# Two first loads issued by ScalarE, folds of a cross attention in another order, and a weight split placed behind a norm, in an eight-core decoder kernel

## Chip, cores and metric

One Trainium2 chip, eight cores, one launch. The time is that of the slowest core, in microseconds of device time. Each core computes 128 of the 1024 output rows (2 batches of 512 tokens); the first layer is computed in full (its batch's 512 tokens) on each of the four cores that share a batch. No core sends anything to another.

## What is computed

Two post-norm decoder layers. Cut to the part that the change touches:

```python
x = _layernorm(x + _L0_attn_ref(x, ...))          # a_ in the kernel; X is the norm behind it
x = _layernorm(x + _L0_xattn_ref(x, ctx_768, ...)) # b_; F is the norm behind it
x = _layernorm(x + _L0_ffn_ref(x, ...))            # c_; 9 units of 512, G is the norm behind it
# then _L1_attn (d_), _L1_xattn (e_), _L1_ffn (f_)

def _L0_xattn_ref(x, context, gamma, beta, Wq, Wkv, Wo, bo, mask):
    xn = layernorm(x) * gamma + beta
    q, (k, v) = xn @ Wq, split(context @ Wkv)      # 16 heads of 64, 77 keys
    dots = where(mask, q @ k.T * 64 ** -0.5, -inf)
    return softmax(dots) @ v @ Wo + bo
```

## The kernel before

Every engine's program is written out by hand and the engines meet in semaphores; nothing is reordered by a scheduler. All matrices lie with 128 partitions; `ps` is PSUM in eight banks.

**Loads.** SyncE issues all of them in the order of `LOADS` (L263), then the nine stages `cw` of layer 0's feed forward. `ident` (64 KB, the identity for transposes) stands third and `cols` (4.5 KB, gains and biases by column) fifth. They share one semaphore (`TOGETHER`), so whoever needs one waits for both. TensorE needs them before its first transpose (L1476), ScalarE before its first eviction (L562).

**Self attention (a_).** VectorE normalizes `x` into `z` (L912) and forms `a_zo`, the difference to the other batch, in two halves (L1048). TensorE transposes both and multiplies them (L1482), ScalarE evicts (L562), VectorE finishes; `a_project` (L1506) makes the output.

**Folds of the cross attention (b_).** The weights are folded over the 77 keys: `b_from_context` (L1513) makes keys and values, four pairs of heads at a time (`k` twice, `vT` twice), L1526 transposes `wxq` (`qT` twice), L1535 multiplies query weights with keys (the 32 matmuls of `z`), L1547 makes `vo`. `B_FOLD` numbers them in their order; PSUM results and evictions are counted by `b_fold_ps` and `b_fold`. ScalarE evicts them (L578 keys, L584 `qT`, L591 values, L599 `z`, L606 `vo`). In between stands the norm X (`norm_twice`, L927): VectorE makes two inverse roots in one chain of eight small instructions, applies one into `z` (TensorE transposes this, `turn(X, z)`, ScalarE evicts 512 columns, L530), then casts the mask, then applies the other into `res`.

**Units of the cross attention.** Eight units (tile t, half of the heads). For each: scores (L1566 mask, L1569), maximum on VectorE (L1108), eight exponentials on ScalarE (L618), sum and reciprocal (L1114, L1115), weighting on GpSimd (L446), transposes (L1577), evictions (ScalarE L631, VectorE L1104), projection (L1620) and `b_add` (L1095). Beside them ScalarE rounds a stage of layer 0's feed forward weights to float16 (`high_c`, L536) and VectorE makes the low part (`split_c`, L1090); stage 5 is the last of this part (`IN_B`).

**Norm F.** After the last unit VectorE takes the statistics of tile 2, asks GpSimd for the roots of tiles 0 to 2 (L1132, `v_ready`), applies them, adds tile 3's projection (`b_add(OT)`), and norms tile 3 in the same way. Then `gap` waits for the router's logits.

## Time and profile before

| | us |
|---|---|
| median of 3 runs | 194.34 (194.05 to 195.5) |
| the profiled execution | 195.71 |
| its span on the slowest core (core 0) | 193.8 |
| spans of all cores | 191.5 to 193.8 |
| PE, DVE, ACT, POOL busy, share of the span | 90%, 72%, 69%, 28% |
| TensorE's granted clock, mean by core | 0.988 to 1.000 |

The span runs from the first to the last instruction of a core; 1.9 us lie around it. Core 0 spends 0 to 20 us in the self attention and the first folds, 20 to 57 us in the cross attention, 57 to 62 us in the norm F, 62 to 112 us in the first feed forward, where TensorE is busy throughout, and the rest in layer 1. A row's idle time in brackets is what its engine waited just before it, and for whom.

### The profile page before, as it was taken

What the parts mean: (1) busy time and instruction counts of PE and PEld (TensorE: products, weight loads), DVE (VectorE), ACT (ScalarE), POOL (GpSimd) and SP (SyncE); (2) the same over time, 40 slices, a digit from 0 to 9 for tenths busy, and PEclk for the clock granted to TensorE, in tenths of its full rate; (3) what the DMA queues carried; (4) which work ended last, traced back from release to release, by engine and by line L of the source; (5) the groups of instructions that cost most, each with busy time, mean ns of one, the idle gap of its engine ahead of it and who ended that gap; (6) DMA issues with size and microseconds to landing.
All of it is one profiled execution on the core that took longest, in us unless ns stands there. A gap on an engine that the chain in (4) does not pass through costs nothing.

```text
span 193.8 us, 5410 instructions; the slowest of 8 cores (191.5 to 193.8 us)
## 1 busy us (share of the span) xinstructions
PE 175.3 (90%) x2194; PEld 128.2 (66%) x2194; DVE 139.7 (72%) x401; ACT 133.6 (69%) x301; POOL 53.8 (28%) x54
## 2 busy tenths in 40 slices
PE   7599999898978999999999998999998888899890
PEld 2279978766864578767777945767876445559780
DVE  1938987778676697999999998999222345439872
ACT  3055989998953999998999997684545653426550
POOL 6400004324331000000060040602995535013461
PEclk9999999999999999999999999999999999999999
DMA  5799979911230003004059400000000000000000
GB/s 116 199 260 372 290 234 325 237 36 31 90 100 25 0 3 93 30 3 123 3 129 355 124 4 0 8 0 3 3 3 5 3 0 0 3 0 3 2 3 15
DMA packets 7377, 15.69 MB, mean 81 GB/s; under 512 B 1955, under 2 KB 4235, under 8 KB 7256
## 3 DMA queue, kind: packets, MB, share of 16 engines
q1 hardware_dynamic: 7352, 15.35, 26.6%
q8 instruction: 17, 0.28, 0.6%
q14 instruction: 8, 0.07, 0.1%
HBM read 15.28 MB, written 0.07 MB: 79 GB/s over the span
## 4 chain that ended last, share of the span: by engine, by line
PE 53%; DVE 18%; ACT 15%; issue 5%; DMA 3%; POOL 2%; SPq 1%; POOLq 0%; ACTq 0%; DVEq 0%
PE ps L1671 11%; PE ps L1682 10%; PE ps L1798 5%; PE ps L1465 4%; ACT arena L618 4%; DMA cols<-in_cols 3%; PE ps L1482 2%; PE ps L1569 2%; PE ps L1620 2%; ACT arena L549 2%; DVE hid L1327 2%; PE ps L2050 2%; ACT arena L542 2%; PE ps L1875 2%; POOL rt L440 2%
## 5 line engine op out<-in xcount | busy, mean ns | idle before, releaser
L1465 PE MATMUL ps<-warm 128*128 128x512 f16 (+1 forms) x135 | 33.8, 392 | 1.2 <-DVE warm L1031 1.2
L440 POOL TENSOR_TENSOR rt<-rt,minus_half 128x1 f32<-128x1 f32 (+3 forms) x12 | 11.0, 916 | 72.3 <-DVE rt L1182 37.3
L1682 PEld LDWEIGHTS ps<-cwf,arena 128*128 128x128 f16 x432 | 24.8, 98 | 1.9
L1682 PE MATMUL ps<-cwf,arena 128*128 128x128 f16 x432 | 25.4, 219 | 0.0
L663 ACT ACTIVATE hid<-ps,fb 128x512 f32<-128x512 f32 x36 | 24.0, 690 | 2.0 <-PE ps L1671 1.8
L1166 DVE SCALAR_TENSOR_TENSOR arena<-hid,arena 128x512 f16<-128x512 f32 x36 | 23.1, 686 | 2.9 <-ACT arena L668 2.9
L1671 PE MATMUL ps<-arena,cwf 128*128 128x512 f16 x108 | 24.8, 379 | 0.0
L1465 PEld LDWEIGHTS ps<-warm 128*128 128x128 f16 x135 | 13.3, 103 | 14.3 <-issue 2.8
L668 ACT ACTIVATE arena<-hid 128x512 f16<-128x512 f32 x36 | 21.8, 637 | 0.0
L446 POOL TENSOR_TENSOR arena<-arena,sm 128x616 f32<-128x616 f32 (+1 forms) x8 | 9.5, 1189 | 36.3 <-DVE sm L1115 36.3
L1671 PEld LDWEIGHTS ps<-arena,cwf 128*128 128x128 f16 x108 | 10.3, 99 | 11.2 <-ACT arena L646 0.2
L618 ACT ACTIVATE arena<-ps,sm 128x77 f32<-128x77 f32 x64 | 15.0, 399 | 0.5 <-DVE sm L1108 0.5
L502 POOL TENSOR_TENSOR arena<-arena 128x1152 f16<-128x1152 f32 x5 | 11.8, 2376 | 3.6 <-ACT arena L549 3.6
L2050 PE MATMUL ps<-hid,arena 128*128 128x128 f16 x162 | 10.5, 219 | 1.1 <-DVE hid L1433 1.1
L1156 DVE SCALAR_TENSOR_TENSOR pre<-ps,comb,pre 128x128 f32<-128x128 f32 x36 | 10.6, 342 | 0.4 <-PE ps L2064 0.2
L1620 PE MATMUL ps<-arena 128*128 128x128 f32 (+1 forms) x80 | 10.3, 277 | 0.5 <-DVE arena L1104 0.5
L1569 PE MATMUL ps<-arena,xT 128*128 128x308 f32 x32 | 10.6, 421 | 0.0
L1372 DVE TENSOR_TENSOR arena<-ps,arena 128x64 f32<-128x64 f32 x14 | 3.1, 225 | 10.4 <-PE ps L1875 10.4
L1620 PEld LDWEIGHTS ps<-arena 128*128 128x128 f32 (+1 forms) x80 | 9.7, 191 | 1.3 <-DVE arena L1104 0.9
L2050 PEld LDWEIGHTS ps<-hid,arena 128*128 128x128 f16 x162 | 9.4, 98 | 1.7 <-DVE hid L1433 1.5
L542 ACT ACTIVATE arena<-arena 128x1152 f16<-128x1152 f32 x9 | 10.4, 1157 | 0.0
L516 POOL TENSOR_TENSOR hid<-hid 128x384 f16<-128x384 f32 x8 | 7.2, 915 | 9.1 <-ACT hid L825 9.1
(294 smaller groups left out, 356.3 us busy)
## 6 DMA issues: line engine op xcount, KB each, us to landing
arena<-in_fw SPq DMA_DIRECT2D x9, 576.0 KB, 4.6
arena<-in_cw SPq DMA_DIRECT2D x5, 512.0 KB, 19.9
hid<-in_cw SPq DMA_DIRECT2D x4, 512.0 KB, 10.1
wx<-in_wxkv SPq DMA_DIRECT2D x1, 768.0 KB, 9.6
tabs<-in_tabs SPq DMA_DIRECT2D x1, 764.0 KB, 18.8
wx<-in_wxq SPq DMA_DIRECT2D x1, 512.0 KB, 10.4
wx<-in_wxo SPq DMA_DIRECT2D x1, 512.0 KB, 8.9
rows<-in_rows SPq DMA_DIRECT2D x1, 452.0 KB, 16.3
```

The costliest lines, as they stand in the source:

```text
L440: nc.gpsimd.tensor_tensor(y, v, minus_half[0:rows, 0:1].to_broadcast([rows, n]), ALU.pow).then_inc(s("v_root"), 1)
L542: nc.scalar.activation(fw[:, 0, e, :], f_stage[:, e % FSLOTS, :], ACT.Copy, scale=WS).then_inc(s("f_whigh"), 1)
L618: ins = nc.scalar.activation(unit(u)[:, j, :], score_ps(u)[:, j // UC, j % UC, :], ACT.Exp, bias=per_head(u, B_MAX)[:, j:j + 1])
L663: nc.scalar.activation(hid[:, g % 2, c, :], ps[:, c, :], ACT.Gelu_apprx_tanh, bias=fb1[:, g, c:c + 1], scale=1.0 / (XS * WS)).then_inc(s(" ...
L668: nc.scalar.activation(hp[:, g % 2, 0, c - 1, :], hid[:, g % 2, c - 1, :], ACT.Copy, scale=HS).then_inc(s("c_high"), 1)
L1166: nc.vector.scalar_tensor_tensor(hp[:, g % 2, 1, c, :], hid[:, g % 2, c, :], HS, hp[:, g % 2, 0, c, :], ALU.mult, ALU.subtract).then_inc(s ...
L1465: mm(ps[:, bank, at:at + w], warm[:, 0:128], warm[:, 0:w], start=start, stop=True, skip_group_check=not start)
L1569: ins = mm(ps[:, bank, 0:UC * CTX], xT[:, 128 * t:128 * t + 128], b_z[:, o:o + UC * CTX], start=False, stop=True, skip_group_check=True)
L1620: ins = mm(ps[:, Y_BANK[t], 0:128], b_pT[0:w, k, :], b_vo[0:w, k, :], start=(k == 0), stop=(k == XK - 1))
L1671: ins = mm(ps[:, c, :], cw[:, p, g, 128 * c:128 * c + 128], xs[:, q, :], start=(i == 0), stop=(i == 2))
L1682: ins = mm(out, hp[:, g % 2, p, c, 128 * t:128 * t + 128], cw[:, q, g, F0 + D * c:F0 + D * c + D], start=(first and i == 0), stop=(c == C0 ...
L2050: ins = mm(ps[:, 2 + 2 * (g % 2) + up, P * c:P * c + P], fw[:, p, g, o:o + P], f_xs[:, q, :], start=(i == 0 and c == 0), stop=(i == 2), sk ...
```

## The change

1. `ident` and `cols` leave SyncE's list; ScalarE issues both as its first two instructions, ahead of its table load.
2. `norm_twice`: the root for the set that is transposed (`z`) is made by GpSimd; VectorE's chain makes the other set's alone, 4 columns wide, and applies `z` after five of its eight instructions.
3. TensorE's folds go `k0, qT, k1, z0, vT0, z1` where they went `k0, k1, qT, vT0, z0, z1`; the last values (`vT1`) go behind the scores of unit 0 instead of ahead of them. ScalarE's evictions go `k0, qT, k1, z`, then `xT` in two halves, then both values.
4. The transposed x goes in two halves of 256 columns through two banks; units 0 to 3 need only the first.
5. VectorE: `split_c(5)` goes from unit 7's place to behind the norm F; statistics and root request of tiles 0 to 2 go ahead of the last copy L1104.
6. GpSimd's `memset(d_L)`, after a root of the norm G, waits until `z` of that norm is written. ScalarE's wait before the feed forward is for the split of stage 3 instead of stage 5.

```diff
-                 ("ident", ident[:, :], a["ident"]),
                  ("wa", wa[:, :, :], a["wa"]),
-                 ("cols", cols[:, :], a["cols"]),
+        BY_ACT = [("ident", ident[:, :], a["ident"]),
+                  ("cols", cols[:, :], a["cols"])]
...
+            root(HT, rt[:, 0, HT:2 * HT], rt[:, 2, HT:2 * HT])
             for u in range(UNITS - 1):
                 weigh(u)
...
             root(HT, rt[:, 0, HT:2 * HT], rt[:, 2, HT:2 * HT])
+            pool.wait_ge(s("z_ready"), TILES_BEFORE[G] + HT)
             nc.gpsimd.memset(d_L, 0.0)
...
+            for name, dst, src in BY_ACT:
+                act.dma_start(dst, src).then_inc(loaded(name), 16)
             act.wait_ge(s("w_scale"), 1)
...
-            b_values(0)
             for g in range(4):
                 b_keys(g)
...
-            turn(X, "x_g", "x_b")
+            act.wait_ge(s("turned"), X)
+            nc.scalar.activation(xT[:, 0:2 * P], ps[:, X_HALF_BANK, 0:2 * P], ACT.Identity, scale=col("x_g"),
+                                 bias=col("x_b")).then_inc(s("xT_ready"), 1)
+            act.wait_ge(s("turned"), X + 1)
+            nc.scalar.activation(xT[:, 2 * P:S], ps[:, TURN_BANK[X], 0:2 * P], ACT.Identity, scale=col("x_g"),
+                                 bias=col("x_b")).then_inc(s("xT_ready"), 1)
+            b_values(0)
             b_values(1)
             high_c(0)
...
-                nc.vector.tensor_scalar(v[:, 0:HT], bn2[:, 0:HT, 1], EPS, None, ALU.add)
-                link(nc.vector.tensor_scalar(v[:, HT:2 * HT], bn2[:, 0:HT, 1], 1.0 + EPS, EPS * EPS, ALU.mult, ALU.add))
-                inv_sqrt(v, y, w)
+                nc.vector.tensor_scalar(v[:, HT:2 * HT], bn2[:, 0:HT, 1], 1.0 + EPS, EPS * EPS, ALU.mult, ALU.add).then_inc(
+                    s("v_ready"), 1)
+                roots[0] += 1
+                link(nc.vector.tensor_scalar(v[:, 0:HT], bn2[:, 0:HT, 1], EPS, None, ALU.add))
+                inv_sqrt(v[:, 0:HT], y[:, 0:HT], w[:, 0:HT], turned_set)
...
-                    split_c(IN_B - 1)
                 if u >= 2 and u % 2 == 0:
                     b_add(t - 1)
-                if u >= 2 and u % 2 == 1:
+                if u == UNITS - 2:
+
+                    dve.wait_ge(s("b_yadd"), OT)
+                    link(stats(pre, OT - 1, OT))
+                    means(0, OT)
+                    nc.vector.tensor_scalar(rt[:, 0, 0:OT], bn2[:, 0:OT, 1], EPS, None, ALU.add).then_inc(
+                        s("v_ready"), 1)
+                    roots[0] += 1
+                if u >= 2 and u % 2 == 1 and t < OT:
...
+            dve.wait_ge(s("v_root"), roots[0])
+            apply(pre, res, rt[:, 2, 0:OT], 0, OT, tell=True)
             b_add(OT)
...
+            split_c(IN_B - 1)
             need(dve, "tabs")
             gap(6)
...
             b_scores(0)
+            b_from_context(1, XI, 7)
```

ScalarE's first instructions, before:

```order
L553 ACT_TABLE_LOAD
L553 ACTIVATE unused<-wscale 128x1
L562 ACTIVATE xT<-ps,cols 128x256 x2
```

and with the change:

```order
L561 DMA ident<-in_ident 128x128
L561 DMA cols<-in_cols 128x9
L557 ACT_TABLE_LOAD
L557 ACTIVATE unused<-wscale 128x1
L568 ACTIVATE xT<-ps,cols 128x256 x2
```

Two issues now stand ahead of the table load; everything else of the start stands as it did.

TensorE from the projection's last half to the scores of unit 1, before (L1513 folds of the context, L1526 `qT`, L1535 `z`, L1459 the transposes of x, L1566 and L1569 the scores):

```order
L1513 MATMUL ps<-ctxT,wx 128x77 x4
L1526 MATMUL ps<-ident,wx 128x128 x8
L1513 MATMUL ps<-ctxT,wx 128x77 x4
L1535 MATMUL ps<-arena 128x77 x16
L1459 MATMUL ps<-ident,z 128x128 x4
L1513 MATMUL ps<-ctxT,wx 128x77 x4
L1566 MATMUL ps<-mask_b,ident_b 128x308
L1569 MATMUL ps<-arena,xT 128x308
L1566 MATMUL ps<-mask_b,ident_b 128x308
L1569 MATMUL ps<-arena,xT 128x308
```

With the change (L1552 `qT`, L1540 the context, L1561 `z`, L1580 the transposes, L1600 and L1603 the scores):

```order
L1552 MATMUL ps<-ident,wx 128x128 x8
L1540 MATMUL ps<-ctxT,wx 128x77 x4
L1561 MATMUL ps<-arena 128x77 x8
L1540 MATMUL ps<-ctxT,wx 128x77 x4
L1561 MATMUL ps<-arena 128x77 x8
L1580 MATMUL ps<-ident,z 128x128 x4
L1600 MATMUL ps<-mask_b,ident_b 128x308
L1603 MATMUL ps<-arena,xT 128x308
L1600 MATMUL ps<-mask_b,ident_b 128x308
L1603 MATMUL ps<-arena,xT 128x308
L1540 MATMUL ps<-ctxT,wx 128x77 x4
```

The first values stand between the two halves of `z`, the last ones behind the scores of unit 0.

ScalarE from the keys to the first exponentials (L618), before:

```order
L578 ACTIVATE arena<-ps 64x308 x4
L584 ACTIVATE arena<-ps 128x512 x2
L591 ACTIVATE arena<-ps 64x4x77 x2
L599 ACTIVATE arena<-ps 128x4x77 x4
L530 ACTIVATE xT<-ps,cols 128x512
L591 ACTIVATE arena<-ps 64x4x77 x2
L536 ACTIVATE cwf<-hid 128x1024
L618 ACTIVATE arena<-ps,sm 128x77 x8
```

With the change (L584 keys, L592 `qT`, L609 `z`, L632 and L635 the halves of x, L601 both values, L540 `high_c`, L627 the exponentials):

```order
L584 ACTIVATE arena<-ps 64x308 x2
L592 ACTIVATE arena<-ps 128x512 x2
L584 ACTIVATE arena<-ps 64x308 x2
L609 ACTIVATE arena<-ps 128x4x77 x4
L632 ACTIVATE xT<-ps,cols 128x256
L635 ACTIVATE xT<-ps,cols 128x256
L601 ACTIVATE arena<-ps 64x4x77 x4
L540 ACTIVATE cwf<-hid 128x1024
L627 ACTIVATE arena<-ps,sm 128x77 x8
```

All four evictions of values now stand between x and the exponentials of unit 0, where two stood.

VectorE at the end of the cross attention, from the weighting of the last unit's half, before (L1090 the split, L1104 the copy, L1132 the request for the roots, L912 their use):

```order
L1120 TENSOR_TENSOR arena<-arena,sm 128x308
L1090 SCALAR_TENSOR_TENSOR cwf<-arena,cwf 128x1024
L902 BN_STATS bn<-pre 128x6
L1095 TENSOR_TENSOR pre<-ps,pre 128x128
L1104 COPY arena<-ps 128x512
L902 BN_STATS bn<-pre 128x6
L907 BN_AGGR bn<-bn 128x2 x3
L1132 TENSOR_SCALAR rt<-bn 128x3
L912 TENSOR_SCALAR res<-pre,bn,rt 128x128 x3
L1095 TENSOR_TENSOR pre<-ps,pre 128x128
```

With the change (L1151 the request, L1125 the copy, L927 the use; L1111, the split, comes 8 rows behind the last of these):

```order
L1141 TENSOR_TENSOR arena<-arena,sm 128x308
L917 BN_STATS bn<-pre 128x6
L1116 TENSOR_TENSOR pre<-ps,pre 128x128
L917 BN_STATS bn<-pre 128x6
L922 BN_AGGR bn<-bn 128x2 x3
L1151 TENSOR_SCALAR rt<-bn 128x3
L1125 COPY arena<-ps 128x512
L927 TENSOR_SCALAR res<-pre,bn,rt 128x128 x3
L1116 TENSOR_TENSOR pre<-ps,pre 128x128
```

The split has left, and the copy stands behind the request.

## Rows read from the trace of the kernel before

**Rows 1.** The view of the cores: span and granted clock of core 6.

```profile
core 6: 192.6 us, clock 0.988
```

**Rows 2.** ScalarE's busy time by stretch, core 0: stretch, length, busy (instructions), PEclk, DMA share, GB/s.

```profile
26.50:43.00 16.50, 16.16 (x52) 1.00 0.72 218
```

**Rows 3.** Instructions in order of time, core 0, start of the kernel: start, length, engine, line.

```profile
9.49 0.66 PE L1476 MATMUL ps<-ident,z 128*128 128x128 f32 x4 [2.32 <-DMA cols<-in_cols]
...
10.18 0.43 DVE L1048 TENSOR_TENSOR arena<-z,arena 128x256 f32<-128x256 f32 x1
...
14.48 0.38 ACT L562 ACTIVATE arena<-ps 128x256 f32<-128x256 f32 x1 [1.46 <-PE ps L1482]
```

**Rows 4.** The same view of core 6.

```profile
10.28 0.43 DVE L1048 TENSOR_TENSOR arena<-z,arena 128x256 f32<-128x256 f32 x1
...
13.39 0.38 ACT L562 ACTIVATE arena<-ps 128x256 f32<-128x256 f32 x1 [1.68 <-PE ps L1482]
```

**Rows 5.** The same view: the first use of x, on core 2 and on core 7.

```profile
3.85 0.87 DVE L902 BATCH_NORM_STATS2 bn<-res 128x6 f32<-128x128 f32 x4 [2.71 <-DMA res<-in_x]
...
4.63 0.87 DVE L902 BATCH_NORM_STATS2 bn<-res 128x6 f32<-128x128 f32 x4 [3.50 <-DMA res<-in_x]
```

**Rows 6.** The page's part 6: the load of cols, KB, us from issue to landing.

```profile
cols<-in_cols SPq DMA_DIRECT2D x1, 4.5 KB, 6.7
```

**Rows 7.** In order of time, core 0, VectorE: norm X, then norm G.

```profile
21.52 1.12 DVE L912 TENSOR_SCALAR z<-pre,bn,rt 128x128 f32<-128x128 f32 x4
...
114.10 0.17 DVE L1240 TENSOR_SCALAR rt<-bn 128x4 f32<-128x4 f32 x1
...
115.48 1.52 DVE L912 TENSOR_SCALAR z<-pre,bn,rt 128x128 f32<-128x128 f32 x4
```

**Rows 8.** In order of time, core 0, TensorE: folds and first scores.

```profile
20.70 2.01 PE L1535 MATMUL ps<-arena 64*128 64x77 f32 x32
...
23.14 1.01 PE L1513 MATMUL ps<-ctxT,wx 96*128 96x77 f32 x8
24.21 0.31 PE L1566 MATMUL ps<-mask_b,ident_b 128*128 128x308 bf16 x1
...
25.52 0.30 PE L1566 MATMUL ps<-mask_b,ident_b 128*128 128x308 bf16 x1
```

**Rows 9.** In order of time, core 0, ScalarE: folds to the second `high_c`.

```profile
21.85 1.64 ACT L599 ACTIVATE arena<-ps 128x308 f32<-128x308 f32 x4
...
24.19 0.86 ACT L591 ACTIVATE arena<-ps 64x308 f32<-64x308 f32 x2
25.07 1.06 ACT L536 ACTIVATE cwf<-hid 128x1024 f16<-128x1024 f32 x1
26.63 1.83 ACT L618 ACTIVATE arena<-ps,sm 128x77 f32<-128x77 f32 x8 [0.50 <-DVE sm L1108]
28.59 0.60 ACT L606 ACTIVATE arena<-ps 128x512 f32<-128x512 f32 x1
```

**Rows 10.** In order of time, core 0, VectorE: end of the cross attention.

```profile
53.55 1.72 DVE L1090 SCALAR_TENSOR_TENSOR cwf<-arena,cwf 128x1024 f16<-128x1024 f32 x1
...
55.59 0.67 DVE L1104 COPY arena<-ps 128x512 f32<-128x512 f32 x1
...
56.85 0.17 DVE L1132 TENSOR_SCALAR rt<-bn 128x3 f32<-128x3 f32 x1
...
58.76 0.28 DVE L1095 TENSOR_TENSOR pre<-ps,pre 128x128 f32<-128x128 f32 x1
```

**Rows 11.** In order of time, core 0, TensorE: a whole projection, then the last one's first part.

```profile
36.86 2.39 PE L1620 MATMUL ps<-arena 128*128 128x128 f32 x20
...
54.96 1.06 PE L1620 MATMUL ps<-arena 128*128 128x128 f32 x8
```

**Rows 12.** In order of time, core 0, VectorE: an undisturbed split, and the router's first row.

```profile
45.29 1.22 DVE L1090 SCALAR_TENSOR_TENSOR cwf<-arena,cwf 128x1024 f16<-128x1024 f32 x1
...
64.04 0.19 DVE L989 TENSOR_TENSOR sm<-ps,rows 128x32 f32<-128x32 f32 x1 [1.64 <-PE ps L1640]
```

More of the change, by code:

```diff
@@ L55 @@
 XZ = XW + 2 * CTX - P
-B_FOLD = {"k": (1, 2), "qT": (3, 4), "vT": (5, 10), "z": (6, 7, 8, 9), "vo": (11, 12, 13)}
+B_FOLD_PS = {"k": (1, 4), "qT": (2, 3), "vT": (7, 10), "z": (5, 6, 8, 9), "vo": (11, 12, 13)}
+B_FOLD = {"k": (1, 4), "qT": (2, 3), "z": (5, 6, 7, 8), "vT": (9, 10), "vo": (11, 12, 13)}
 KQ = HT + 1
@@ L307, in need @@
                     eng.wait_ge(loaded(n), 16 * len(TOGETHER.get(n, (n,))))
-        X, F, G, EX, H = range(5)
+        X, F, G, EX, H = range(1, 6)
         A_HALVES = [(h, slice(2 * P * h, 2 * P * h + 2 * P), range(2 * h, 2 * h + 2), 4 * h) for h in range(2)]
@@ L315, in program @@
         OWN_BANK = 5
+        X_HALF_BANK = 5
         NI = UNITS + LAG
@@ L573, in _, with b_keys_of @@
             act.wait_ge(s("b_zero"), 1)
-            for g in range(2):
-                act.wait_ge(s("b_fold_ps"), B_FOLD["k"][g])
+            def b_keys_of(g):
+                act.wait_ge(s("b_fold_ps"), B_FOLD_PS["k"][g])
                 for k in range(2):
@@ L596, in b_keys @@
             def b_keys(g):
[L597 removed]
+                act.wait_ge(s("b_fold_ps"), B_FOLD_PS["z"][g])
                 half, k = divmod(g, 2)
@@ L651, in _ @@
             need(act, "fb1")
-            c_done(act, IN_B - 1)
+            c_done(act, 3)
             for g in range(NE):
@@ L929, in norm_twice, with turned_set @@
                 v, w, y = (rt[:, k, 0:2 * HT] for k in range(3))
-                nc.vector.tensor_scalar(v[:, 0:HT], bn2[:, 0:HT, 1], EPS, None, ALU.add)
-                link(nc.vector.tensor_scalar(v[:, HT:2 * HT], bn2[:, 0:HT, 1], 1.0 + EPS, EPS * EPS, ALU.mult, ALU.add))
-                inv_sqrt(v, y, w)
-                apply(src, dst2, y[:, HT:2 * HT], tell=True)
-                if between:
-                    between()
+                def turned_set():
+                    dve.wait_ge(s("v_root"), roots[0])
+                    apply(src, dst2, y[:, HT:2 * HT], tell=True)
+                    if between:
+                        between()
+                nc.vector.tensor_scalar(v[:, HT:2 * HT], bn2[:, 0:HT, 1], 1.0 + EPS, EPS * EPS, ALU.mult, ALU.add).then_inc(
[3 more added lines that the diff above has]
+                inv_sqrt(v[:, 0:HT], y[:, 0:HT], w[:, 0:HT], turned_set)
                 link(apply(src, dst, y))
@@ L1122, in _ @@
                                             ALU.mult).then_inc(s("b_prob_dve"), 1)
-                    split_c(IN_B - 1)
                 if u >= 2 and u % 2 == 0:
                     b_add(t - 1)
-                if u >= 2 and u % 2 == 1:
-                    dve.wait_ge(s("b_yadd"), t)
-                    ins = stats(pre, t - 1, t)
-            link(ins)
-            means(0, OT)
-            apply(pre, res, root(rt[:, 2, 0:OT], nc.vector.tensor_scalar(rt[:, 0, 0:OT], bn2[:, 0:OT, 1], EPS, None,
-                                                                         ALU.add)), 0, OT, tell=True)
+                if u == UNITS - 2:
[6 more added lines that the diff above has]
+                if u >= 2 and u % 2 == 1 and t < OT:
+                    dve.wait_ge(s("b_yadd"), t)
+                    stats(pre, t - 1, t)
+            dve.wait_ge(s("v_root"), roots[0])
+            apply(pre, res, rt[:, 2, 0:OT], 0, OT, tell=True)
             b_add(OT)
@@ L1538, in _ @@
                             ins.then_inc(s("b_fold_ps"), 1)
+                if g == 0:
+                    b_from_context(0, XI, 4)
             def b_out_values(g):
@@ L1548, in b_out_values @@
                 ins.then_inc(s("b_fold_ps"), 1)
-            turn(X, z)
-            b_from_context(1, XI, 7)
-            pe.wait_ge(s("xT_ready"), X + 1)
+            for n in range(HT):
+                pe.wait_ge(s("z_ready"), TILES_BEFORE[X] + n + 1)
+                ins = nc.tensor.transpose(ps[:, (X_HALF_BANK, TURN_BANK[X])[n // 2], P * (n % 2):P * (n % 2) + P],
+                                          z[:, n, :], ident[:, :])
+                if n % 2 == 1:
+                    ins.then_inc(s("turned"), 1)
             def b_scores(u):
@@ L1561, in b_scores @@
                     pe.wait_ge(s("b_fold"), B_FOLD["z"][3])
+                    pe.wait_ge(s("xT_ready"), X)
+                if u == 4:
+                    pe.wait_ge(s("xT_ready"), X + 1)
                 for b in range(2):
```

14 lines of the change are left out of this document (7 added, 7 removed).

## The prediction, made before the change was run

> **What bounds the kernel now.** I read the view of the cores first. Core 0 is the slowest with 193.8 us; core 6 follows with 192.6 us [rows 1]. A change of the start is worth only what it takes from the slowest core before the next one is the slowest. Then I followed the chain of waits. Its first long piece is the landing of cols: on core 0 TensorE stands idle for 2.32 us and begins its transposes at 9.49 us [rows 3]. From there the chain stays on TensorE to the first scores, then alternates between ScalarE and TensorE through the units, since ScalarE is busy for 16.16 of 16.50 us there [rows 2]; near the end of the cross attention VectorE carries it, with a split of 1.72 us in the middle [rows 10]. The feed forward behind it is TensorE's throughout and layer 1 is one rigid chain. So the change can be worth something at three places, and all later work moves by the sum.
>
> **The loads.** ScalarE's only work at that time is a table load, and nothing needs ScalarE before the first transposes are done, so two issues ahead of it are free. How soon a load issued by ScalarE lands, no row shows. The nearest is cols on SyncE's queue, 6.7 us from issue [rows 6]; even that, from an issue at about 1.2 us, is 7.9 us, before TensorE can do much. What is late next is VectorE's second half of a_zo. On core 6 TensorE waited for it, not for cols: from its start at 10.28 us to ScalarE's next eviction at 13.39 us there are 3.11 us [rows 4]. On core 0 the same distance is 14.48 - 10.18 = 4.30 us [rows 3]. So core 0 can win 4.30 - 3.11 = 1.19 us and core 6 nothing; both then have a span of 192.6 us. That is the upper end of this term.
>
> The lower end: ident and cols now travel beside x, and every step of VectorE's start hangs on x. By the Trainium skill (DMA: Bandwidth & Descriptors, section Issuing engines are not separate DMA queues) loads issued by several engines run on the same 16 DMA engines and interleave, so issuing from ScalarE saves only issue time. That speaks against the change; by it the 1.19 us would be cut by whatever x loses. No row shows the two side by side. The price of x being late is bounded by the spread of its landing over the cores now, 4.63 - 3.85 = 0.78 us [rows 5]; below, zero. I take 0.3, nearer to zero, as the two loads are 68 KB against 256 KB of x. The term for the profiled execution is -1.19 + 0.3 = **-0.9** us.
>
> **The folds.** I set the row times of core 0 against the new order and leave the shift of the start out. TensorE does the same work up to the end of the second half of z, so it ends at 22.71 as before [rows 8]. Now ScalarE: its last two z evictions wait for that, 2 x 0.41 us (a quarter of 1.64 each [rows 9]), to 23.6; the first half of x, 0.4, to 24.0. The scores of unit 0 start at about 24.1, where they started at 24.21 [rows 8]: nothing is gained, since what is saved by half an eviction is lost by z being evicted late. GpSimd's root may let VectorE apply z a little earlier: from the request to the apply there are 115.48 - 114.10 = 1.38 us in the norm G, where the same code stands already [rows 7]. But z is complete at 21.52 + 1.12 = 22.64 even now [rows 7], and TensorE reaches the transposes at 22.71. So it gains nothing; if the root were late, the first half of x would still be covered for about 0.5 us by ScalarE's z evictions.
>
> What follows is late. The last values run on TensorE behind the scores of unit 0: 24.1 + 1.3 (the scores of a unit, 25.52 - 24.21 [rows 8]) + 0.9 (a group of L1513, whose row has 1.01 with the latency of its last matmul [rows 8]) = 26.3. ScalarE stands in order before them: half of x, values 0, to 25.3; it waits a microsecond for values 1 and evicts them, 0.86, to 27.2; `high_c(0)` 1.06, to 28.26; only then the exponentials of unit 0. They began at 26.63 [rows 9]. They take about 1.8, so the `vo` eviction behind them starts at 30.07 instead of 28.59 [rows 9], where TensorE's `vo` had set the time. That is 30.07 - 28.59 = **+1.48** us. ScalarE is full from there [rows 2], so it is not won back. VectorE's `split_c(0)` waits for the same `high_c(0)`, with the maximum of unit 1 and the sum of unit 0 queued behind it and GpSimd and TensorE behind those; this comes to the same 1.5 us, not more. Were there slack after all, this term would be 0, its lower bound.
>
> **The end of the cross attention.** Before, the split began at 53.55, and from its end (55.27) to the end of the root request (57.02) VectorE needed 1.75, the copy's 0.6 among it [rows 10]. Without the split and with the copy last, the request is out at 53.6 + 1.15 = 54.75 and the copy ends at about 55.5. TensorE began the first part of the last projection at 54.96 [rows 11]; the copy is now there before this part ends, so the projection runs through like the one of 2.39 us [rows 11], to 57.35. GpSimd's root runs beside it, and the apply is over by 56.7. So the last `b_add` starts at 57.4 instead of 58.76 [rows 10]: **-1.35** us. If TensorE paused between its parts as before, it would be -0.7; if the whole 1.72 came off, -1.7. Behind it everything (statistics, root, apply, transpose) follows in the old distances.
>
> The split itself now stands where VectorE waits 1.64 us for the logits [rows 12]. Undisturbed it takes 1.22 us [rows 12] and fits. The 1.72 us of rows 10 would miss by 0.1; at that time GpSimd was weighting. The Trainium skill (SBUF — State Buffer, section Who interferes with whom) says that a VectorE instruction with two SBUF inputs contends with GpSimd instructions that read SBUF. The trace agrees, 1.72 against 1.22; GpSimd has nothing to do in the new place, so the cost is zero by the rule as by the row. The load of the second `fw` stage is issued some 7 us later behind this split; its user stands 20 us later.
>
> **The rest.** GpSimd's delayed memset makes the 1.52 us apply of the norm G [rows 7] more like 1.12, but the chain there runs through ScalarE's rounding of the weights, which keeps the eviction waiting anyhow: nothing.
>
> **Sum.** -0.9 + 1.48 - 1.35 = -0.8 us for the profiled execution: 195.71 to 194.9. That execution lies 1.4 us above the median of the runs shown, 194.34. If its excess is just the late cols of core 0, an ordinary run has none of the 1.19 to win and comes to +0.3 + 1.48 - 1.35 = +0.4 us; if it is what profiling adds, the ordinary run wins all, -0.8. I take three quarters of the 1.19: -0.9 + 0.3 + 0.1 = -0.5, so **193.8 us**. Its own range is 193.0 to 194.7.
>
> **The rivals.**
> A. ScalarE's lateness is absorbed: unit 0 starts late but the units behind have room. For it: the exponentials now wait 0.50 us for the maximum [rows 9], and TensorE and VectorE have gaps in the units. Against it: 16.16 of 16.50 us. It gives 193.8 - 1.48 = 192.3 us.
> B. Slower: ident and cols beside x delay x. Place: VectorE's first instruction; price: up to 0.78 us, and the late cols of core 0 was an accident of one execution, so nothing is won. It gives 194.34 + 0.78 + 0.13 = 195.2 us. It decides from a delay of 0.4 us on, when an ordinary run is no faster than before. This is also what the cited rule on queues would do here.
> C. The split's gain is not there: TensorE waits for something else in the last projection (the weighting of unit 7, the third eviction). The projection's start at 54.96 is set by unit 7's weighting, which stays. It gives 193.8 + 1.35 = 195.1 us.
> D. The reordering does what it is for and the first scores start a good half microsecond earlier, with ScalarE waiting less than I think: 193.0 us, inside the own range.
>
> **Numbers.** Chances: forecast with D 0.60, A 0.17, B 0.13, C 0.10. The range takes in A, B and C in part: 192.1 to 195.2. One per cent, 1.9 us, is about what a measurement of this kernel can tell from no change: faster means under 192.4, which is the better half of A and a little of the forecast's tail, 0.14; slower means over 196.3, the far tail of B and C, 0.04; the same 0.82.
>
> **What would show it.** In the profile of the changed kernel: TensorE's first transposes released by VectorE's z, not a DMA, near 7.6 us; the distance from the last L1048 to the eviction 3.1 us on every core; x's first use 0 to 0.8 us later; ScalarE with two waits of about 1 us, ahead of the third z eviction and ahead of the last values, and the first exponentials 4.1 us behind the start of the first scores (2.4 before); the last projection unbroken, and a wait for the roots of under 0.3 us; the split 1.22 us long with some wait left behind it. The prediction is wrong if the exponentials start less than 3 us behind the scores, if the units' distances shrink behind unit 0, or if the slowest core's start depends on another load.

## The result, and the profile after

| | before | after |
|---|---|---|
| median, us | 194.23 (194.05 to 195.5, 4 runs) | 197.82 (196.78 to 198.62, 4 runs) |
| ratio to before | | 1.0154 (1.0092 to 1.0216) |
| the profiled execution | 195.71 | 197.38 |
| spans of the cores | 191.5 to 193.8 | 190.6 to 195.6 |

The kernel became slower by 1.5%, where a gain of half a microsecond was forecast; 197.82 us lies above the range of 192.1 to 195.2. Ratios here and below are taken over the fast executions alone, while the medians also hold a few slow ones (the longest took 216.4 us, with cores at a granted clock of 0.81), so the two can differ by up to half a per cent. The view of the cores after the change shows where (it answers to [rows 1]):

```profile
core 0: 190.6 us, clock 0.996
core 1: 195.1 us, clock 0.985
core 2: 195.6 us, clock 0.981
...
core 7: 195.4 us, clock 0.986
```

Cores 0, 3, 4, 5 and 6 end at 190.6 to 191.8 us. Four of them are 0.5 to 3.2 us ahead of their own spans before; core 4, with 191.8 against 191.5, is not. Three cores are 3.3 to 5.0 us behind these five, and one slow core is enough. The chain of waits in the profile of core 2, with each item's share of the span, names what it hangs on; where `cols` was, there is now `x_oth`, the other batch's x:

```profile
PE ps L1706 11%; PE ps L1717 10%; PE ps L1492 7%; PE ps L1833 5%; ACT arena L627 4%; DMA arena<-in_x_oth 3%; PE ps L1654 3%; PE ps L1509 3%; ACT cwf L540 2%; PE ps L1540 2%; ACT arena L553 2%; PE ps L1910 2%; PE ps L2085 2%; ACT arena L546 2%; PE ps L1603 2%
```

**The start.** In order of time, core 2 (answers to [rows 3, 5]; L917 is the old L902, L1503 the old L1476, L1069 the old L1048, L627 the old L618):

```profile
4.64 0.87 DVE L917 BATCH_NORM_STATS2 bn<-res 128x6 f32<-128x128 f32 x4 [3.51 <-DMA res<-in_x]
...
8.06 0.87 DVE L917 BATCH_NORM_STATS2 bn<-arena 128x6 f32<-128x128 f32 x4 [1.94 <-DMA arena<-in_x_oth]
...
9.46 1.11 DVE L927 TENSOR_SCALAR z<-res,bn,rt 128x128 f32<-128x128 f32 x4
...
9.95 1.11 PE L1503 MATMUL ps<-ident,z 128*128 128x128 f32 x4 [3.60 <-DVE z L927]
...
12.46 0.42 DVE L1069 TENSOR_TENSOR arena<-z,arena 128x256 f32<-128x256 f32 x1
```

The same view of core 0, where nothing is late:

```profile
4.05 0.87 DVE L917 BATCH_NORM_STATS2 bn<-res 128x6 f32<-128x128 f32 x4 [2.92 <-DMA res<-in_x]
...
5.45 0.87 DVE L917 BATCH_NORM_STATS2 bn<-arena 128x6 f32<-128x128 f32 x4
...
7.33 1.01 PE L1503 MATMUL ps<-ident,z 128*128 128x128 f32 x4 [0.52 <-DVE z L927]
...
9.84 0.42 DVE L1069 TENSOR_TENSOR arena<-z,arena 128x256 f32<-128x256 f32 x1
...
12.95 0.38 ACT L568 ACTIVATE arena<-ps 128x256 f32<-128x256 f32 x1 [1.68 <-PE ps L1509]
```

On core 0 the step did what it is for: TensorE begins at 7.33 us instead of 9.49, and from the last a_zo to ScalarE's eviction there are 12.95 - 9.84 = 3.11 us. On core 2 VectorE, which works in order, has the statistics of `x_oth` ahead of the apply that writes `z`; `x_oth` comes late, so z is late too and TensorE stands idle for 3.60 us. The landings of core 7, the latest (loads with their KB and the us from issue to landing):

```profile
res<-in_x SPq DMA_DIRECT2D x1, 256.0 KB, 4.4
arena<-in_x_oth SPq DMA_DIRECT2D x1, 256.0 KB, 8.0
wa<-in_wa SPq DMA_DIRECT2D x1, 256.0 KB, 9.6
ident<-in_ident ACTq DMA_DIRECT2D x1, 64.0 KB, 3.7
cols<-in_cols ACTq DMA_DIRECT2D x1, 4.5 KB, 7.8
```

`x_oth` landed 3.5 to 5.3 us from its issue on all cores before; now 3.7 to 5.4 on five cores and 7.4, 6.8 and 8.0 on cores 1, 2 and 7. What changed around it is in SyncE's queue. Core 7 before:

```profile
1.23 0.49 SPq L406 DMA_DIRECT2D arena<-in_x_oth  x1
...
2.31 0.43 SPq L406 DMA_DIRECT2D wa<-in_wa  x1
...
4.20 0.42 SPq L406 DMA_DIRECT2D wx<-in_wxkv  x1
```

and core 7 after:

```profile
1.23 0.49 SPq L408 DMA_DIRECT2D arena<-in_x_oth  x1
1.77 0.49 SPq L408 DMA_DIRECT2D wa<-in_wa  x1
...
3.25 1.07 SPq L408 DMA_DIRECT2D wx<-in_wxkv  x1
```

`wa` (256 KB) is issued 0.54 us earlier and `wxkv` (768 KB) 0.95 us earlier, while `x_oth` is issued when it always was. All of them travel on the same DMA engines: from 4 to 7 us these were busy for 0.47 of the time on core 7 before and 0.97 after. A busy queue alone isn't enough, though. On core 5, where `x_oth` was not late, the share after is 0.83.

**The clock.** On the three late cores the granted clock falls behind the idle time. Core 2 by stretch (stretch, length, busy of PE, PEld, DVE, ACT, POOL, granted clock, DMA share, GB/s):

```profile
9.00:10.00 1.00, 0.05 (x1) 0.08 (x1) 0.97 (x8) 0.00 (x0) 0.37 (x1) 1.00 0.92 251
11.00:12.00 1.00, 1.00 (x4) 0.63 (x3) 0.90 (x4) 0.66 (x2) 0.00 (x0) 0.50 1.00 299
13.00:14.00 1.00, 1.00 (x4) 0.71 (x4) 0.00 (x0) 0.70 (x2) 0.00 (x0) 0.50 0.99 367
15.00:16.00 1.00, 1.00 (x7) 0.80 (x6) 0.42 (x1) 0.00 (x0) 0.00 (x0) 1.00 1.04 397
```

The granted clock is 0.50 from 11 to 14 us, its lower level of 1.2 GHz, just when the self attention starts. From the last a_zo to the first exponentials there are 18.4 to 18.5 us on these three cores and 17.4 on the other five: 1.0 to 1.1 us more.

**The folds.** Core 2, folds to the first exponentials (answers to [rows 8, 9]; L1561 z, L1540 keys and values, L609 eviction of z, L632 and L635 the halves of x, L601 eviction of values):

```profile
24.03 1.12 PE L1561 MATMUL ps<-arena 64*128 64x77 f32 x16
...
25.18 0.75 ACT L609 ACTIVATE arena<-ps 128x308 f32<-128x308 f32 x2 [1.35 <-PE ps L1561]
...
26.53 0.29 PE L1600 MATMUL ps<-mask_b,ident_b 128*128 128x308 bf16 x1 [0.79 <-ACT xT L632]
...
28.88 0.86 ACT L601 ACTIVATE arena<-ps 64x308 f32<-64x308 f32 x2 [1.31 <-PE ps L1540]
...
29.76 1.06 ACT L540 ACTIVATE cwf<-hid 128x1024 f16<-128x1024 f32 x1
...
30.84 1.83 ACT L627 ACTIVATE arena<-ps,sm 128x77 f32<-128x77 f32 x8
```

The exponentials begin 30.84 - 26.53 = 4.31 us behind the start of the scores, where they began 26.63 - 24.21 = 2.42 behind it [rows 8, 9].

**The end of the cross attention.** Core 2 (answers to [rows 10 to 12]; L1151 root request, L1125 copy, L1116 `b_add`, L1111 split, L1010 router's first row):

```profile
58.80 0.17 DVE L1151 TENSOR_SCALAR rt<-bn 128x3 f32<-128x3 f32 x1
...
59.01 0.69 DVE L1125 COPY arena<-ps 128x512 f32<-128x512 f32 x1
59.02 2.40 PE L1654 MATMUL ps<-arena 128*128 128x128 f32 x20
...
59.94 0.86 DVE L927 TENSOR_SCALAR res<-pre,bn,rt 128x128 f32<-128x128 f32 x3 [0.24 <-POOL rt L442]
61.46 0.29 DVE L1116 TENSOR_TENSOR pre<-ps,pre 128x128 f32<-128x128 f32 x1 [0.66 <-PE ps L1654]
...
65.15 1.23 DVE L1111 SCALAR_TENSOR_TENSOR cwf<-arena,cwf 128x1024 f16<-128x1024 f32 x1
...
66.72 0.19 DVE L1010 TENSOR_TENSOR sm<-ps,rows 128x32 f32<-128x32 f32 x1 [0.35 <-PE ps L1675]
```

**The last output.** The store of the result, from issue to landing, on core 0 before and on core 2 after:

```profile
out_x<-res SPq DMA_DIRECT2D x1, 64.0 KB, 2.2
```

```profile
out_x<-res SPq DMA_DIRECT2D x1, 64.0 KB, 1.6
```

It takes 1.8 to 2.2 us on the eight cores before and 1.5 to 1.6 after. From its issue to the end of the span there are 2.43 us before and 1.94 after, on the mean of the cores. So 0.5 us is won at the very end.

**The sum.** Three distances split the stretch up to the first feed forward. "First exps" is from the start of the last a_zo to the first exponentials, "units" from there to the end of the last ones, "end" from there to the first gelu:

| | last a_zo | first exps | units | end | rest | span |
|---|---|---|---|---|---|---|
| before, core 0 | 10.18 | 16.45 | 25.43 | 10.53 | 131.2 | 193.8 |
| after, core 2 | 12.46 | 18.38 | 25.28 | 9.18 | 130.3 | 195.6 |
| difference | +2.28 | +1.93 | -0.15 | -1.35 | -0.9 | +1.8 |

The +1.93 is 2.1 us of the folds and 1.0 us of the clock, less the 1.18 us of the late `cols`. On the two cores of before that waited least for `cols` (3 and 6) "first exps" is 15.27, on the five undisturbed cores of after 17.38 or 17.39. The "rest" is 129.6 to 131.2 us on the cores before and 128.8 to 130.3 after: it differs as much between cores of one kernel, but its lower end has moved, by the faster store.

### The profile page after: what moved, and what is told of

Same layout as the page of the kernel before. It is cut to its first block, busy times and chain, and to the rows that moved or that the text cites. A ratio compares the mean times of both kernels' runs of the same rounds, so it can differ in the third digit from the quotient of the medians.

```text
span 195.6 us, 5415 instructions; the slowest of 8 cores (190.6 to 195.6 us)
## 1 busy us (share of the span) xinstructions
PE 177.2 (91%) x2194; PEld 130.0 (66%) x2194; DVE 139.4 (71%) x401; ACT 134.1 (69%) x302; POOL 55.0 (28%) x55
## 4 chain that ended last, share of the span: by engine, by line
PE 59%; ACT 17%; DVE 12%; issue 4%; DMA 3%; POOL 2%; POOLq 0%; SPq 0%; ACTq 0%; DVEq 0%
PE ps L1706 11%; PE ps L1717 10%; PE ps L1492 7%; PE ps L1833 5%; ACT arena L627 4%; DMA arena<-in_x_oth 3%; PE ps L1654 3%; PE ps L1509 3%; ACT cwf L540 2%; PE ps L1540 2%; ACT arena L553 2%; PE ps L1910 2%; PE ps L2085 2%; ACT arena L546 2%; PE ps L1603 2%
## 5 line engine op out<-in xcount | busy, mean ns | idle before, releaser
L1492 PE MATMUL ps<-warm 128*128 128x512 f16 (+1 forms) x135 | 34.7, 399 | 1.2 <-DVE warm L1052 1.2
L442 POOL TENSOR_TENSOR rt<-rt,minus_half 128x1 f32<-128x1 f32 (+3 forms) x13 | 12.0, 922 | 83.7 <-DVE rt L1209 37.3
L627 ACT ACTIVATE arena<-ps,sm 128x77 f32<-128x77 f32 x64 | 14.9, 388 | 0.0
L1603 PE MATMUL ps<-arena,xT 128*128 128x308 f32 x32 | 10.7, 421 | 0.0
```

The lines of the kernel that those rows point to most:

```text
L442: nc.gpsimd.tensor_tensor(y, v, minus_half[0:rows, 0:1].to_broadcast([rows, n]), ALU.pow).then_inc(s("v_root"), 1)
L627: ins = nc.scalar.activation(unit(u)[:, j, :], score_ps(u)[:, j // UC, j % UC, :], ACT.Exp, bias=per_head(u, B_MAX)[:, j:j + 1])
L1492: mm(ps[:, bank, at:at + w], warm[:, 0:128], warm[:, 0:w], start=start, stop=True, skip_group_check=not start)
L1603: ins = mm(ps[:, bank, 0:UC * CTX], xT[:, 128 * t:128 * t + 128], b_z[:, o:o + UC * CTX], start=False, stop=True, skip_group_check=True)
```

## Experiments

Ratios are to the kernel before, with their 95% intervals. Two theories stood against each other from the start: the **loads** on ScalarE's queue make the kernel slower (L), or the **folds** do (R). Within L: L1, two queues side by side are what delays `x_oth`; L2, it is SyncE's later loads, which move up as two issues leave its queue. L2a blames `wa` among these, L2b the larger `wxkv`.

### One part alone

**1. The changed kernel with its two loads back in SyncE's list.**

```diff
+                 ("ident", ident[:, :], a["ident"]),
                  ("wa", wa[:, :, :], a["wa"]),
+                 ("cols", cols[:, :], a["cols"]),
...
-            for name, dst, src in BY_ACT:
-                act.dma_start(dst, src).then_inc(loaded(name), 16)
```

> The changed kernel with ident and cols back in SyncE's list; all its other edits stay. Theory L (the loads cost, the rest is about even): no core's first use of x_oth later than 6.6 us, TensorE's granted clock 1.00 from 10 to 20 us on every core, and a time of 193.5 us: before's 194.2, +0.6 for the folds (last a_zo to first gelu, 51.87 against 51.25 us on cores that VectorE holds), -1.35 for the end of the cross attention. Rival R (the new fold order is what costs, through ScalarE's lateness): it stays at 197 us.

194.52 us, ratio 0.9978 (0.9947 to 1.0009). `x_oth` is used by 6.21 us on every core, the granted clock is 1.00 from 10 to 20 us everywhere. All the slowness is gone with the loads. What is left of the change is worth nothing measurable: "first exps" is 17.39 at least, "end" 9.17 or 9.18.

**2. The kernel before with the two loads issued by ScalarE, nothing else.** The diff is item 1 of the change.

> The kernel before with only ident and cols issued by ScalarE. Theory L: on one to three cores x_oth is first used at 8 us or later, TensorE stands idle some 3.6 us before its first transposes, its clock from 10 to 20 us is 0.83 there, and the time is that of the changed kernel or a little more, 197 to 198.5 us. Rival R: 193.5 to 194.5 us.

197.68 us, ratio 1.0138 (1.0062 to 1.0213, 4 runs): as much as the whole change costs, from this one edit. The cores that are late are others, 3 and 7 above all:

```profile
core 3: 195.9 us, clock 0.980
...
core 7: 197.1 us, clock 0.976
```

On core 7 the first use of `x_oth`:

```profile
8.21 0.87 DVE L904 BATCH_NORM_STATS2 bn<-arena 128x6 f32<-128x128 f32 x4 [2.17 <-DMA arena<-in_x_oth]
```

Two more cores use it at 7.11 and 7.18 us and keep the clock; their "first exps" is the undisturbed 15.27.

**3. The end of the cross attention alone** (item 5 and the last sentence of item 6; the diff shows the split's move only).

```diff
-                    split_c(IN_B - 1)
...
+            split_c(IN_B - 1)
             need(dve, "tabs")
```

> The kernel before with only the split of stage 5 behind the norm F, the root request ahead of the last copy, and ScalarE's wait for stage 3 in place of 5. Both theories: the distance from the end of the last exponentials to the first gelu goes from 10.53 to 9.18 us, as it is in the changed kernel, and nothing else changes: 194.2 - 1.35 = 192.9 us.

193.01 us, ratio 0.9921 (0.988 to 0.9962); "end" is 9.17 or 9.18 on all eight cores, 10.52 or 10.53 before. This is the one part that was shown to pay by itself.

### What delays `x_oth`

**4. The slots kept.** The loads of experiment 2, and SyncE still issues two loads of the same sizes, into tiles that nobody reads, where `ident` and `cols` stood.

```diff
+                 ("ident2", ident2[:, :], a["ident"]),
                  ("wa", wa[:, :, :], a["wa"]),
+                 ("cols2", cols2[:, :], a["cols"]),
```

> As e2_loads_alone, but SyncE still issues two loads of the same size at the old places (into tiles that nobody reads), so its later loads start no earlier than before. Within theory L this tells two causes apart. Theory L1 (the loads on ScalarE's queue travel beside x and x_oth and hold up their last packets): as e2, x_oth at 7 us or later on some core and 197 us or more. Theory L2 (wa, wxkv and the others, issued about 1 us earlier once the two slots are gone, are what x_oth collides with): x_oth at 6.6 us at the latest, and 193.5 to 194.5 us.

196.07 us, ratio 1.0024 (0.998 to 1.0069). The median lies above the 193.5 to 194.5 us of L2 and below the 197 of L1, so the time alone doesn't decide. The profiled execution does: more bytes are under way than in experiment 2 and two queues are in use, yet `x_oth` lands within 5.3 us on every core, and the first gelu starts by 62.1 us, where the latest of before was at 62.65. What makes this execution long (194.3 us on core 1) lies behind that point, where the kernel's program is the old one; it was not traced further. L1 falls. The price of the bytes beside x is to be seen here too: x is first used at 4.49 to 5.02 us, 0.6 later than before on the mean.

**5. `wa` behind x.** Experiment 2, and SyncE waits for x to land before it issues `wa`.

```diff
             for name, dst, src in LOADS:
+                if name == "wa":
+                    need(sp, "x")
                 sp.dma_start(dst, src).then_inc(loaded(name), 16)
```

> The kernel before with ident and cols issued by ScalarE, and with one wait put into SyncE's queue: the load of wa and all behind it are issued only once x has landed (about 3.5 to 4 us into the span). Theory L2 (the late x_oth comes from SyncE's further loads, which move up about 1 us when two issues leave its queue): x_oth keeps the DMA engines to itself but for ident and cols; VectorE uses it first by 6.3 us on every core, TensorE's granted clock is 1.00 from 10 to 20 us on all of them, from the last a_zo to the first exponentials there are 15.3 us everywhere, and the time is that of before or up to 0.5 us less, 194.0 to 194.8 us. Theory L1 (two queues side by side are themselves what delays x_oth): one to three cores still use x_oth first at 7 us or later, and the time is 197 us or more, as with the two loads moved alone. If wa itself or wxkv then comes too late, TensorE waits for it ahead of its first projection and the distance from the last a_zo to the first exponentials grows on every core alike: the milestones tell it.

194.72 us, ratio 0.9989 (0.9951 to 1.0027). Core 7:

```profile
4.30 0.34 SPq L408 DMA_DIRECT2D wa<-in_wa  x1
...
6.70 0.87 DVE L906 BATCH_NORM_STATS2 bn<-arena 128x6 f32<-128x128 f32 x4 [0.90 <-DMA arena<-in_x_oth]
```

That first use at 6.70 us is the latest of the eight, 0.4 us over the 6.3 that L2 asked for; core 1 is at 6.55 and the others at 5.42 to 5.85. The clock stays at 1.00 from 10 to 20 us, and "first exps" is 15.27 on seven cores and 15.37 on one: `wa` 2 us later than before costs nothing. The outcome is the one that L2 asked for, and L1's 197 us is not.

**6. Which of the moved loads.** First: experiment 2 with `wa` in its old place in time (the small `head8` ahead of it), `wxkv` two slots early.

```diff
-                 ("wa", wa[:, :, :], a["wa"]),
                  ("head8", tabs[:, 0:P], a["tabs"][:, 0:P]),
+                 ("wa", wa[:, :, :], a["wa"]),
```

> e2_loads_alone with head8 (64 KB) and wa (256 KB) swapped in SyncE's list. wa is then issued at 2.3 us, as in the kernel before, wxkv and the rest still about 1 us earlier. Theory L2a (a 256 KB load directly behind x_oth is what holds it up): x_oth at 6.6 us at the latest, 194 to 195 us. Theory L2b (it is the 768 KB of wxkv, issued at 3.3 instead of 4.2 us): x_oth still at 7 us or later on some core, 196.5 us or more.

Second: only `ident` goes to ScalarE, `cols` stays behind `wa`; so `wa` is as close behind `x_oth` as in the changed kernel, and `wxkv` comes one slot early.

```diff
-                 ("ident", ident[:, :], a["ident"]),
                  ("wa", wa[:, :, :], a["wa"]),
                  ("cols", cols[:, :], a["cols"]),
...
+        BY_ACT = [("ident", ident[:, :], a["ident"])]
```

> The kernel before with ident alone issued by ScalarE; cols stays on SyncE behind wa. SyncE's issues from wa on move up by one slot, about half a microsecond, where both loads moved make it one for wa and two for what follows. Theory L2 with wa itself as the culprit (L2a): wa is as close behind x_oth as in the changed kernel, so one or two cores still use x_oth at 7 us or later and lose the clock; 196 to 197.7 us. L2b (the later 768 KB of wxkv): it comes up by one slot instead of two, the lateness is half as frequent, 195 to 196.5 us. L1 (two queues side by side): as bad as both moved, 197 us or more, as ident is 64 of the 68 KB.

The times are 195.53 and 195.06 us, the ratios 1.003 (0.9989 to 1.0071) and 1.0035 (1.0001 to 1.0069). In the profiled execution of the first, one core of eight was still late (`x_oth` used at 8.0 us, clock 0.83 from 10 to 20 us); in the second none, the latest use is at 6.43 us. Neither load alone, moved as far as in the change, gives its 1.5%; with both it appears. Neither L2a nor L2b holds by itself, and how much is issued close behind `x_oth` seems to count; no run varies the amount alone. Why it strikes some cores and not others, and other ones in each execution, stays open.

A profile is one execution, and lateness is a matter of chance from core to core. The spans of all cores are known for every run, so late cores can be counted. Cores with a span of 194.5 us or more, in the executions below 205 us:

| | late cores |
|---|---|
| before, in all groups of runs | 10 of 680 |
| after | 6 of 32 |
| experiment 2 (both loads on ScalarE) | 7 of 32 |
| experiment 8 (the same, longer warming) | 14 of 80 |
| experiment 6, `wa` in its old place | 2 of 80 |
| experiment 6, `ident` alone | 1 of 80 |
| experiment 4 (slots kept) | 1 of 72 |
| experiment 5 (`wa` behind x) | 1 of 80 |
| experiment 1 (loads back on SyncE) | 0 of 80 |
| experiment 7 (after, `wa` behind x) | 0 of 72 |

One core in five or six is late where both loads have left SyncE's queue and nothing holds the next ones back, and about one in seventy or fewer elsewhere, where a low clock later in the program can also carry a core over the mark. This carries L2 further than the single profiles do.

**7. The whole changed kernel, with `wa` behind x.** The edit of experiment 5, on the kernel after.

> The changed kernel, whole, with one wait added: SyncE issues wa and what follows only once x has landed. Theory L2 (the slowness of the changed kernel is SyncE's moved-up loads and nothing else of the change): x_oth is used by 6.7 us on every core, the granted clock is 1.00 from 10 to 20 us on all of them, from the last a_zo to the first exponentials there are 17.4 us on every core (the folds' cost of 2.1 us remains), from the last exponentials to the first gelu 9.2 us; the spans lie within 190.5 and 193 us, and the time is 194.0 to 194.8 us, like the changed kernel with its loads on SyncE (ratio 0.998). Rival: the folds' order or the later bytes keep a part of the lateness in the whole kernel, 196 us or more.

194.69 us, ratio 1.0013 (0.9978 to 1.0048), spans 191.0 to 193.1. `x_oth` is used by 6.39 us on every core, "first exps" is 17.38 or 17.39 and "end" 9.17 or 9.18 on all of them. One wait in SyncE's queue takes the slowness away, with ScalarE's loads in place, and leaves the folds' cost and the end's gain where they were.

### The clock

**8. Warming for longer.** Experiment 2 with 27 instead of 17 warming matmuls ahead of TensorE's first transposes.

```diff
-W = (17, 2, 4, 5, 3, 18, 4, 1, 19, 3, 3, 12, 8, 3, 17, 3, 0, 5, 2, 0, 3, 2, 4, 2, 2, 6)
+W = (27, 2, 4, 5, 3, 18, 4, 1, 19, 3, 3, 12, 8, 3, 17, 3, 0, 5, 2, 0, 3, 2, 4, 2, 2, 6)
```

> e2_loads_alone with 27 instead of 17 warming matmuls at the start, so that TensorE is busy until about 9.4 us. The late x_oth stays. If the granted clock of 0.83 from 10 to 20 us comes from the idle stretch before the first transposes, it is 1.00 here even on a core whose x_oth is late, and such a core has 15.3 us from the last a_zo to the first exponentials where it had 15.8 to 16.0; undisturbed cores lose at most what the longer warming delays their first transposes by. The time stays at 196 to 198 us, since the landing itself is the larger part. The rival, that the clock falls for another reason there, keeps 0.83.

197.61 us, ratio 1.0083 (1.004 to 1.0127). `x_oth` is late on four cores in the profiled execution, which with 198.68 us is one of the longest of the ten. Cores 0, 2 and 4 (8.11, 7.92 and 7.58 us) keep the clock, core 6 (8.96) loses it. Without the longer warming all six cores that used `x_oth` at 8.0 us or later lost it (three in the changed kernel, two in experiment 2, one in experiment 6); here core 0, which stands idle for no time ahead of its transposes, keeps it. This points to the idle time. First transposes of cores 2 and 6:

```profile
9.80 1.01 PE L1478 MATMUL ps<-ident,z 128*128 128x128 f32 x4 [0.78 <-DVE z L914]
```

```profile
10.85 1.01 PE L1478 MATMUL ps<-ident,z 128*128 128x128 f32 x4 [1.84 <-DVE z L914]
```

"First exps" is 15.27 on the three and 16.26 on core 6: the clock's part is 1.0 us here as well. In the kernel before, core 2 stood idle for 2.34 us ahead of the same transposes, for `cols`, and kept 1.00. In experiment 2, core 7 lost it behind 2.44 us. So its length isn't all that counts, and what else does stays open. The longer warming has a price of its own: on cores 3 and 5, where `x_oth` is in time, TensorE reaches its transposes only at 9.06 and 9.87 us, and "first exps" is 16.04 and 16.11.

### The folds

**9. The last values back ahead of the first scores.** Experiment 1 with one pair of lines exchanged.

```diff
-            b_scores(0)
             b_from_context(1, XI, 7)
+            b_scores(0)
```

> e1_after_loads_sync with the last values back ahead of the scores of unit 0 on TensorE; ScalarE's order stays. Theory V (ScalarE waits for the last values behind the scores, 1.3 us, with all later work queued behind): that wait is gone, the distance from the last a_zo to the first exponentials falls from 17.39 to about 16.2 us, and the time from 194.5 to about 193.4. Rival: TensorE gives the 0.85 us back ahead of the scores and the units start no earlier: 17.4 us, 194.5.

194.46 us, ratio 0.9944 (0.9907 to 0.998). "First exps" is 16.10 on core 7, which `cols` held up least, where it was 17.39. On the others `cols` still delays it, to between 16.28 and 17.14. Core 2, scores, `high_c` and exponentials:

```profile
23.36 0.29 PE L1598 MATMUL ps<-mask_b,ident_b 128*128 128x308 bf16 x1
...
25.31 1.06 ACT L540 ACTIVATE cwf<-hid 128x1024 f16<-128x1024 f32 x1
...
26.39 1.84 ACT L625 ACTIVATE arena<-ps,sm 128x77 f32<-128x77 f32 x8
```

26.39 - 23.36 = 3.03 us from scores to exponentials instead of 4.31, here and on core 7. The place of the last values is worth 17.39 - 16.10 = 1.3 us. The other 16.10 - 15.27 = 0.8 us belongs to the rest of the order (z evicted late, both values behind x).

### A better version

**10. The end alone, and `cols` directly behind `ident` on SyncE's queue** (ahead of `wa`; no load by ScalarE).

```diff
                  ("ident", ident[:, :], a["ident"]),
-                 ("wa", wa[:, :, :], a["wa"]),
                  ("cols", cols[:, :], a["cols"]),
+                 ("wa", wa[:, :, :], a["wa"]),
```

> e3_split_alone with one more edit: in SyncE's list cols stands directly behind ident, ahead of wa; ScalarE issues nothing. If the only thing that the change could win at the start is the wait for cols, this wins it: cols lands by 6.5 us on all cores, the distance from the last a_zo to the first exponentials is 15.27 us on every core (15.27 to 16.4 in e3), x stays where it is, and the time is 0.3 to 0.8 us under e3's 193.0. The rival, that wa now pushed back by cols, or x_oth with small packets close behind, costs as much: no gain, or a core with x_oth at 7 us.

**11. The end alone, and `ident` by ScalarE.**

> The last kernel with the change's end of the cross attention (split behind the norm, copy last) added. The end of the cross attention is worth -1.35 us on every core whatever the start does (measured so in the run with that part alone), so this is 1.3 us under the kernel with ident alone on ScalarE: 193.7 to 196.3 us by the theories there. It is the last candidate for a better version than the two kernels; if it lies above 193.0 us, loading by ScalarE has nothing to give to this kernel in any form tried.

192.82 us, ratio 0.9885 (0.9832 to 0.9938), and 193.07 us, 0.9906 (0.9874 to 0.9937). Both are faster than the kernels before and after, and neither can be told from the end alone (0.9921, 0.988 to 0.9962). In experiment 10 `cols` lands 4.6 to 5.6 us from its issue, but "first exps" is 15.27 to 16.09 and not 15.27 everywhere, so TensorE still waits for it on some cores. The gain is that of the end; the place of the loads adds nothing that these runs can show.

## Why the prediction was wrong

**The loads: wrong, and this decided the case.** The forecast priced the step at -1.19 us for the late `cols` and +0.3 us for x. Both were right as far as they went. The late `cols` had cost core 0 of before 1.18 us of "first exps" (16.45 against 15.27), and it is gone; x is first used at 4.05 to 5.13 us, on the mean 4.53 against 4.19, that is +0.34; TensorE's first transposes are released by z and no longer by a DMA; the distance of 3.11 us from a_zo to the eviction, expected on every core, is there on core 0, while core 2 needs 16.56 - 12.46 = 4.10 at its lower clock. The step that failed is the sentence that what is late next is the second half of a_zo, with x as the only load that could lose, by 0.78 us at most. SyncE's own queue was left out: two issues fewer ahead of `wa` move `wa` up by 0.54 us and `wxkv` by 0.95, and they share the DMA engines with `x_oth`. `x_oth` was first used at 8.06 to 9.28 us on three cores, and the whole slowness came with the two loads alone (1.0138). Experiments 4, 5 and 7 keep ScalarE's loads and hold SyncE's later loads back, and the slowness goes. The Trainium skill, cited there (DMA: Bandwidth & Descriptors, section Issuing engines are not separate DMA queues), says that issuing from another engine saves only issue time. The trace agrees, with 0.54 and 0.95 us saved in SyncE's queue, and by experiments 4, 5 and 7 this saved time was itself the harm.

One reading of the rows was wrong as well, without effect: core 6 with 192.6 us does not follow core 0. Core 2 does, with 193.1 us, and it had waited longest for `cols` ("first exps" 17.07).

Rival B had the sign but the wrong mechanism: its price ended at x's 0.78 us, and what was late was `x_oth`, by up to 9.28 - 5.79 = 3.5 us in first use against core 0 of before. The last clause of "what would make it wrong", a slowest core whose start depends on another load, is what happened. The chance of 0.04 for slower came from the far tails of B and C, and B's was bounded by x's spread.

The clock wasn't in the forecast at all; it is 1.0 us on the late cores, 2.4 GHz to 1.2 GHz from about 11 to 14 us on core 2.

**The folds: right in mechanism, too small.** +1.63 us to the first exponentials was in the forecast's working (from -0.11 at the scores' start and +1.74 from there) and +1.48 in its sum; 2.12 were measured (17.39 - 15.27), 1.97 once the units have won 0.15 back. The scores-to-exponentials distance was forecast as 4.1 and is 4.31. The rest is at the scores' start: from the last a_zo to it there are 12.84 us in the kernel with the end alone (core 2) and 22.91 - 9.84 = 13.07 after (core 0), +0.23 where -0.11 was forecast. The mis-sized term is "TensorE ends at 22.71 as before": the second fold of z ends 11.69 us behind the last a_zo (20.41 + 1.12 - 9.84, core 0), and 11.34 us behind it in the old order. ScalarE's two waits of about a microsecond, ahead of the third z eviction and ahead of the last values, are there: 1.35 and 1.31. Rival A, that the lateness is absorbed, falls: the units are 25.28 long against 25.43. So does rival D: the first scores start 0.23 later, not half a microsecond earlier.

**The end: right.** -1.35 was forecast, 10.53 - 9.18 = 1.35 measured, on every core and in each kernel that has it. The last projection runs unbroken in 2.40 us and the wait for the roots is 0.24 us. Rival C falls. The kernel with this edit alone takes 193.01 us.

**The split in its new place: right.** 1.23 us, and 0.35 us of wait are left behind it on core 2, so it is covered by little.

**The norms and the root on GpSimd: right.** The norm G writes `z` in 1.12 us instead of 1.52, as said, and gains nothing by it: ScalarE's eviction behind it starts 55.06 us after the first gelu (core 0 after) and 55.07 before (core 3), since it waits its turn behind the rounding of the weights.

**Not in the forecast: the last store.** The 0.5 us of the last output is a gain that no term names. The store lands in 1.5 or 1.6 us in the changed kernel and in experiments 1, 7 and 9, and in 1.8 to 2.3 us in all the other kernels here. So it belongs neither to the two loads nor to the end of the cross attention, nor to the place of the last values. Which of the other edits brings it, and how, stays open.

**What the parts come to.** With the loads cured (experiment 7) the change is 2.12 - 0.15 - 1.35 = +0.6 us from a_zo to the first gelu on an undisturbed core, less 0.5 us at the last store and less what a late `cols` cost before: 1.0013, no difference. The forecast said much the same of the whole, -0.5 us, but partly by luck: the folds cost 0.5 us more than it had, and a store that it didn't have gave about as much back.

## What to carry to other kernels

Moving a small load to another engine's queue also moves every load behind it on the old queue. List the issue times of the whole queue before and after, and ask of each load that the start hangs on what now travels beside it; a wait in the queue (experiments 5 and 7) or an unchanged slot (experiment 4) kept it in time here. In a program on eight cores the price is that of the worst core: four of eight had shorter spans in the profiled execution, and the time rose. A lateness that strikes a core by chance is better counted over many executions than read from one.

## What was not expected of the hardware

- Two issues fewer ahead of 1 MB of loads made a 256 KB load land 5.9 to 8.0 us from its issue instead of 3.5 to 5.3, on three or four cores of eight and on different ones in each execution (experiments 2 and 8 and the changed kernel), while the others stayed at 3.7 to 5.4. It is no smooth function of what is issued: moving `wa` by one slot and `wxkv` by one gave none late in the execution looked at, moving `wxkv` by two gave one. Over all executions it is 27 late cores of 144 with both loads away from SyncE, and 3 of 160 in the two halfway kernels.
- TensorE idle for 1.84 us ahead of the self attention's first transposes was followed by the lower clock on one core, and 2.34 us idle (core 2 before) was not; wherever the clock fell there, it cost 0.6 to 1.1 us up to the first exponentials.
- The store of 64 KB at the very end landed in 1.5 or 1.6 us from issue in four kernels and in 1.8 to 2.3 us in ten, with the same size and the same queue.
